# Rounding and scaling of the last four row tiles divided between VectorE and GpSimd, with a re-timed order, in a decoder layer on one core

## The chip, the cores and the metric

The kernel runs on one core of a Trainium2 chip. The metric is the device time of one execution in microseconds (us). One execution was also taken by the hardware profiler; its rows are what the prediction reads.

## What is computed

A pre-norm decoder layer on x (4 batches, 512 tokens, 128 channels), in fp32 except for the stacked query and key parts in bf16:

```python
x = x + attn(layernorm(x))        # 16 heads of 8, latent keys and values (32), rope, causal softmax, @ W_o
x = x + xattn(layernorm(x), ctx)  # 8 heads of 64 over 32 context rows, softmax, @ Wo + bo
x = x + ffn(layernorm(x))         # 128 -> 352 -> 128

def fp4_quant_dequant(x):         # blocks of 16 along the last dim
    scale = max(|xb|) / 6
    q = GRID[searchsorted(MID, |xb / scale|)] * sign(xb) * scale
def ffn(x):
    gate, y = fp4_linear(x, w_gate), fp4_linear(x, w_up)
    return fp4_linear(silu(gate) * y, w_down)      # fp4_linear quantises its input and its weight
```

What matters here is the quantisation. It is done for every row tile of 128 tokens twice: on the 128 channels that go into the feed-forward part (step names ending in x), and on the 352 hidden values (names ending in h).

## The kernel before

The 2048 tokens are 16 row tiles of 128, numbered 0 to 15; batch b holds tiles 4b to 4b+3. Attention runs in 24 slots (`SLOTS`): a batch, a group of four heads and a range of row tiles. What follows attention is done per row tile (and for tiles 0 to 11 in pairs, `GROUPS`), by a chain of steps over all engines: output projection and first residual (`x1`), statistics (`stats2`, `mv2`, `var2`, `rstd2`), cross-attention (`sim`, `xmax`, `xsh`, `xexp`, `xden`, `xrden`, `xprob`, `xo`), second residual `x2`, then the quantisation of x: `maxx` (largest magnitude per block), `recipx`, `normx` (multiply by the reciprocal), `magx` (ScalarE: a large multiple of the magnitude), `clampx` (a floor), `sumx` (add), `roundx` (subtract the large number again, which leaves the rounded value), `dqx` (multiply by the block's scale, which `var3`, `rstd3` and `scalex` made). TensorE transposes the result (`dqxT_mm`, L1763), ScalarE copies it (`dqxT`), and the feed-forward part follows: `gate` (L1771), `tanh`, `gated`, `up` (L1774), `hid`, and the same quantisation of hid: `maxh`, `reciph`, `normh`, `magh`, `clamph`, `sumh`, `roundh`, `dqh`; then `dqhT_mm` (L1779), `dqhT`, `down` (L1786), `outr` (L1446) and a store from SyncE's queue.

The order is not left to a scheduler. Tables (`SLOT_AT`, `ROW_AT`, `PROJECT_AT`, `SIDE_AT`, `WEIGHT_AT`, `SET_UP_AT`) give each step of each slot or tile a tick, and every engine's program is written by a loop over the ticks, in which it emits those steps that are its own. So the tables fix each engine's order; when an instruction runs is decided by semaphores. `hold` entries are matmuls whose results nobody reads (L1486).

Seven steps are shared between two engines by the list `SHARED`: `xprob` (L595), `normx` (L599), `roundx` and `roundh` (`round_off`, L579), `dqx` and `dqh` (`scale_back`, L584) and `normh` (L614). For tiles 0 to 11 they are in GpSimd's program, for tiles 12 to 15 (`TAIL_ROW` = 12) in VectorE's. At tile 12 the engine that takes a step over first waits until the other has finished that step for the tiles before. The helper's line is the same on either engine; other lines that the prediction names are L1184 (`clampx`, `clamph`), L1189 (`sumx`, `sumh`), L1417 (`gated`), L1425 (`hid`), L1389 (`x2`), L916 (`magx`, `magh`), L1080 (`xexp`), L1757 (`xo`), L767 (`var3`), L772 (`rstd2`, `rstd3`), L804 (`scalex`). The tile `space` holds many of the carved buffers, so a row names it for xprob, normx, magx, gated and others alike; 128 columns are a step on x, 352 a step on hid.

Of the kernel before, what the change touches and what calls it, by code (L numbers as in the profile page):

```python
# [1853 lines left out]
```

## Time and profile before

| | us |
|---|---|
| median of 3 runs (range) | 281.14 (280.35 to 282.89) |
| the profiled execution's own time | 281.89 |
| its span (first to last instruction) | 280.1 |
| VectorE busy in the span | 241.7 |
| TensorE busy | 250.5 |
| ScalarE busy | 192.7 |
| GpSimd busy | 179.8 |

The 1.8 us between the span and the profiled execution's own time lie around the program. Engines are called PE (TensorE), PEld (its weight loads), DVE (VectorE), ACT (ScalarE), POOL (GpSimd) and SP (SyncE) in rows. Instructions of one engine can overlap a little: the next one's start may lie before the recorded end of the one before.

### The profile page before, as it was taken

The numbers are of one execution on the slowest core, as the hardware profiler recorded it, in microseconds if no ns is written. First come the engines' busy times: TensorE is split into PE (matmuls) and PEld (weight loads), VectorE is DVE, ScalarE is ACT, GpSimd is POOL, SyncE is SP. The second block draws the span as 40 slices with busy tenths as digits, with TensorE's granted clock in tenths as the row PEclk, the third lists the DMA queues.
The fourth block names the chain that finished last, engine by engine and source line by source line (L and its number), as shares of the span: only waits on it lengthen the run. The fifth ranks groups of instructions, "written<-read, shape, count | busy, mean of one in ns | idle before, by whom it ended". The sixth has DMA issues, their size and how long they took to land.

```text
span 280.1 us, 7098 instructions
## 1 busy us (share of the span) xinstructions
PE 250.5 (89%) x2050; PEld 131.4 (47%) x2067; DVE 241.7 (86%) x954; ACT 192.7 (69%) x417; POOL 179.8 (64%) x341
## 2 busy tenths in 40 slices
PE   2998897989988888998899999989999999888885
PEld 1754564434334243442346446434545654555354
DVE  1459689589899868999999999999999978899994
ACT  5439969698885777388577788776678787545432
POOL 8969998499861325458773577776647896685100
PEclk9999999599999899999999999999999999999999
DMA  6920743463400353000264000000000000000001
GB/s 186 231 66 2 257 83 115 142 169 116 145 2 4 98 132 114 2 2 21 96 163 85 4 1 2 22 4 1 13 2 3 11 22 2 0 11 22 0 11 37
DMA packets 20157, 16.80 MB, mean 60 GB/s; under 512 B 1896, under 2 KB 19544, under 8 KB 20120
## 3 DMA queue, kind: packets, MB, share of 16 engines
q1 hardware_dynamic: 19592, 15.77, 20.3%
q10 hardware_dynamic: 528, 0.59, 0.7%
q8 instruction: 17, 0.28, 0.4%
q14 instruction: 20, 0.16, 0.2%
HBM read 8.83 MB, written 7.34 MB: 58 GB/s over the span
## 4 chain that ended last, share of the span: by engine, by line
PE 36%; DVE 22%; issue 16%; POOL 13%; ACT 8%; DMA 3%; SPq 1%; DVEq 0%; POOLq 0%; ACTq 0%
PE pvp L1691 9%; DVE summed L1297 7%; PE mxp L1643 4%; ACT probs L1044 4%; PE mxp L1542 3%; PE st L1676 3%; PE misc L1771 2%; POOL probs L781 2%; PE misc L1518 2%; DMA wq_in<-in_L_attn_W_q 2%; POOL turned L898 1%; PE misc L1740 1%; ACT turned L910 1%; POOL turned L555 1%; PE misc L1774 1%
## 5 line engine op out<-in xcount | busy, mean ns | idle before, releaser
L1297 DVE CUSTOM_DVE_ANT_0 summed<-mxp,causal 128x256 bf16<-128x256 f32 (+3 forms) x256 | 112.4, 482 | 10.7 <-PE mxp L1643 9.6
L1044 ACT ACTIVATE probs<-st 128x1024 f32<-128x1024 f32 (+2 forms) x80 | 70.9, 886 | 21.4 <-PE st L1676 19.2
L781 POOL TENSOR_SCALAR_AFFINE_SELECT probs<-probs 128x256 f32<-128x256 f32 x128 | 48.5, 409 | 36.2 <-ACT probs L1044 36.1
L1691 PE MATMUL pvp<-probs,va 128*32 128x256 f32 (+3 forms) x640 | 48.7, 399 | 0.4 <-POOL probs L781 0.2
L1643 PE MATMUL mxp<-ks,qs 48*128 48x256 bf16 (+3 forms) x256 | 34.7, 307 | 4.0 <-DVE rmax L1297 2.9
L910 ACT ACTIVATE space<-misc 128x256 f32<-128x256 f32 (+5 forms) x53 | 23.3, 443 | 15.4 <-PE misc L1779 6.2
L1676 PE MATMUL st<-qs,ks 50*128 50x256 bf16 (+3 forms) x264 | 28.7, 277 | 3.6 <-ACT probs L1044 2.3
L1643 PEld LDWEIGHTS mxp<-ks,qs 48*128 48x128 bf16 x256 | 11.1, 94 | 26.6 <-issue 11.8
L1691 PEld LDWEIGHTS pvp<-probs,va 128*32 128x32 f32 x640 | 15.1, 110 | 17.5 <-issue 10.7
L1297 DVE DVE_READ_ACCUMULATOR2_ANT rmax<- 128x1 f32 x256 | 21.0, 82 | 0.0
L1676 PEld LDWEIGHTS st<-qs,ks 50*128 50x128 bf16 x264 | 10.0, 94 | 22.2 <-ACT probs L1044 9.5
L772 POOL TENSOR_TENSOR rstd<-var,halfneg 128x2 f32<-128x2 f32 (+2 forms) x24 | 18.1, 756 | 1.9
L579 POOL TENSOR_TENSOR tanh<-tanh,space 128x352 f32<-128x352 f32 x12 | 11.2, 933 | 10.1 <-DVE tanh L1189 10.1
L1486 PE MATMUL pvp<-causal,identb 128*128 128x512 bf16 x49 | 15.8, 406 | 0.4 <-issue 0.2
L1044 ACT ACTIVATE probs<-misc 128x768 f32<-128x768 f32 (+2 forms) x16 | 13.2, 825 | 1.3 <-PE misc L1676 1.2
L1786 PE MATMUL misc<-wdT,space 128*128 128x128 f32 (+1 forms) x84 | 12.6, 286 | 1.3 <-ACT space L910 0.8
L1786 PEld LDWEIGHTS misc<-wdT,space 128*128 128x128 f32 (+1 forms) x84 | 10.6, 191 | 4.6 <-ACT space L910 2.2
L910 ACT ACTIVATE nrows<-mxp 8x256 bf16<-8x256 bf16 (+1 forms) x24 | 10.5, 436 | 2.5 <-PE mxp L1652 2.1
L1771 PE MATMUL misc<-wguT,space 128*128 128x352 f32 x28 | 11.6, 495 | 0.5 <-ACT space L910 0.2
L1774 PE MATMUL misc<-wguT,space 128*128 128x352 f32 x28 | 11.5, 493 | 0.5 <-DVE space L1417 0.5
L910 ACT ACTIVATE parts<-turned 128x512 bf16<-128x512 f32 x16 | 9.9, 625 | 1.9 <-POOL turned L555 1.4
L898 POOL TENSOR_TENSOR turned<-turned,sin 128x512 f32<-128x512 f32 x6 | 7.7, 1287 | 4.5 <-ACT turned L910 4.4
(261 smaller groups left out, 554.1 us busy)
## 6 DMA issues: line engine op xcount, KB each, us to landing
parts_dram<-parts SPq DMA_DIRECT2D x8, 384.0 KB, 2.5
qs<-parts_dram SPq DMA_DIRECT2D x14, 192.0 KB, 3.5
...
qs<-nrows SPq DMA_DIRECT2D x32, 2.0 KB
```

Of the source, the lines that this page charges most:

```text
L772: g.tensor_tensor(rstd, var, halfneg[:, 0:var.shape[1]], ALU.pow).then_inc(s["rstd" + name], 1)
L781: last = g.affine_select(out=m, in_=m, compare_op=ALU.is_ge, fill=0.0, base=0, pattern=[[0, 2], [1, P]], channel_multiplier=-1)
L910: return nc.scalar.activation(dst, src, ACT.Copy, scale=scale)
L1044: nc.scalar.activation(probs[n % 2][:, 2 * pair:2 * pair + 2, at:at + w], (st2, misc2)[SCORE_SIDE[FIRST_SCORE[n] + u]][:, :] .rearrange("p ...
L1297: last = v.tensor_tensor_reduce(out=summed[:, u % 2, e * w:(e + 1) * w], in0=mxp[u % 3][:, e * w:(e + 1) * w], in1=causal[:, S - w:S], sca ...
L1486: mm(banks[bank][:, :], identb[:, :], causal[:, :], start=True, stop=True)
L1643: last = mm(units[r][:, e * w:(e + 1) * w], qs[b % 2][rows, c, i * P:(i + 1) * P], ks[b % 2][rows, c, 0:w], start=True, stop=True)
L1676: last = mm(pair[r][:, at:at + w], ks[b % 2][rows, c, j * P:(j + 1) * P], qs[b % 2][rows, c, q0:q0 + w], start=True, stop=True)
L1691: last = mm(pvp[32 * i:32 * i + 32, q0:q0 + w], va[b % 2][:, j, GH * g + i, :], probs[n % 2][:, i, at:at + w], start=(j == 0 and n % SHARE ...
L1771: mm(m[:, 0:FF], dqxT[:, r, :], wguT[:, 0, :], start=True, stop=True).then_inc(s["gate_mm"], 1)
L1774: mm(m[:, 0:FF], dqxT[:, r, :], wguT[:, 1, :], start=True, stop=True).then_inc(s["up_mm"], 1)
L1786: last = mm(m[:, 0:DM], dqhT[0:w, k % R, c * P:(c + 1) * P], wdT[0:w, c, :], start=(c == 0), stop=(c == 2))
```

## The change

A second list, `MOVED`, takes three of the seven shared steps: only `xprob`, `normh` and `roundh` go over to VectorE at tile 12. The other four, `normx`, `roundx`, `dqx` and `dqh`, stay on GpSimd for all tiles. That is 16 instructions (four steps, four tiles) which leave VectorE's program and enter GpSimd's. All tick tables are written anew; the number of `hold` entries falls from 77 to 71, and the last tick from 1712 to 1706. The description also speaks of the first variance ahead of the selection matrices.

```diff
         SHARED = ("xprob", "normx", "roundx", "dqx", "normh", "roundh", "dqh")
+        MOVED = ("xprob", "normh", "roundh")
...
-            if k == TAIL_ROW:
+            if k == TAIL_ROW and step in MOVED:
                 wait(eng, step + "_d", n)
...
# GpSimd's program, rows() and row()
-                if step in SHARED and k < TAIL_ROW:
+                if step in SHARED and (k < TAIL_ROW or step not in MOVED):
...
# VectorE's program, rows() and row()
-                if step in SHARED and k >= TAIL_ROW:
+                if step in MOVED and k >= TAIL_ROW:
...
# one line of a table; PROJECT_AT["var"][0] = 15 and SET_UP_AT["select"] = [4, 23] stand in both kernels
-          "dqh": [721, 755, 941, 972, 1111, 1169, 1297, 1337, 1442, 1515, 1522, 1575, 1646, 1680, 1697, 1700],
+          "dqh": [722, 756, 938, 958, 1123, 1164, 1297, 1336, 1441, 1520, 1527, 1579, 1638, 1665, 1690, 1696],
```

What the new tables do is seen in the engines' programs. Lines of the kernel after are two or one lower than those of before (L584 is L582, L579 is L577, L599 is L598, L614 is L613, L767 is L766).

GpSimd before, where tiles 12 and 13 are prepared and tiles 9 to 11 are still in the hidden quantisation:

```order
L579 TENSOR_TENSOR tanh<-tanh,space 128x352
L614 TENSOR_TENSOR tanh<-hid,reciph 128x352
L804 TENSOR_TENSOR scalex<-maxx,rstd3 128x8
L767 TENSOR_SCALAR var3<-sums3 128x1
L772 TENSOR_TENSOR rstd3<-var3,halfneg 128x1
L579 TENSOR_TENSOR tanh<-tanh,space 128x352
L584 TENSOR_TENSOR tanh<-tanh,maxh 128x352 x2
L804 TENSOR_TENSOR scalex<-maxx,rstd3 128x8
```

The same place after:

```order
L598 TENSOR_TENSOR space<-x2,recipx 128x128
L613 TENSOR_TENSOR tanh<-hid,reciph 128x352
L803 TENSOR_TENSOR scalex<-maxx,rstd3 128x8
L766 TENSOR_SCALAR var3<-sums3 128x1
L577 TENSOR_TENSOR space<-space 128x128
L771 TENSOR_TENSOR rstd3<-var3,halfneg 128x1
L582 TENSOR_TENSOR space<-space,scalex 128x128
L598 TENSOR_TENSOR space<-x2,recipx 128x128
L577 TENSOR_TENSOR tanh<-tanh,space 128x352
L582 TENSOR_TENSOR tanh<-tanh,maxh 128x352 x2
```

Four instructions of 128 columns (`normx`, `roundx`, `dqx` of tile 12, `normx` of tile 13) stand ahead of `roundh` of tile 10 and the two `dqh` of tiles 9 and 10.

The end of GpSimd's program before:

```order
L579 TENSOR_TENSOR tanh<-tanh,space 128x352
L584 TENSOR_TENSOR tanh<-tanh,maxh 128x352
L767 TENSOR_SCALAR var3<-sums3 128x1
L772 TENSOR_TENSOR rstd3<-var3,halfneg 128x1
L804 TENSOR_TENSOR scalex<-maxx,rstd3 128x8
L767 TENSOR_SCALAR var3<-sums3 128x1
L772 TENSOR_TENSOR rstd3<-var3,halfneg 128x1
L804 TENSOR_TENSOR scalex<-maxx,rstd3 128x8
```

The end of GpSimd's program after:

```order
L577 TENSOR_TENSOR space<-space 128x128
L803 TENSOR_TENSOR scalex<-maxx,rstd3 128x8
L582 TENSOR_TENSOR space<-space,scalex 128x128
L598 TENSOR_TENSOR space<-x2,recipx 128x128
L766 TENSOR_SCALAR var3<-sums3 128x1
L771 TENSOR_TENSOR rstd3<-var3,halfneg 128x1
L803 TENSOR_TENSOR scalex<-maxx,rstd3 128x8
L577 TENSOR_TENSOR space<-space 128x128
L582 TENSOR_TENSOR space<-space,scalex 128x128
L582 TENSOR_TENSOR tanh<-tanh,maxh 128x352 x4
```

The x steps of tiles 14 and 15 and all four `dqh` of tiles 12 to 15 now end GpSimd's program; before, it ended with the last `scalex`.

The end of VectorE's program before (from `normh` of tiles 14 and 15):

```order
L614 TENSOR_TENSOR tanh<-hid,reciph 128x352 x2
L584 TENSOR_TENSOR tanh<-tanh,maxh 128x352
L1184 TENSOR_SCALAR space<-space 128x352
L1446 SCALAR_TENSOR_TENSOR space<-misc2,x2 128x128
L1189 SCALAR_TENSOR_TENSOR tanh<-tanh,space 128x352
L1184 TENSOR_SCALAR space<-space 128x352
L579 TENSOR_TENSOR tanh<-tanh,space 128x352
L1189 SCALAR_TENSOR_TENSOR tanh<-tanh,space 128x352
L584 TENSOR_TENSOR tanh<-tanh,maxh 128x352
L579 TENSOR_TENSOR tanh<-tanh,space 128x352
L584 TENSOR_TENSOR tanh<-tanh,maxh 128x352
L1446 SCALAR_TENSOR_TENSOR space<-misc2,x2 128x128
```

The same place after:

```order
L613 TENSOR_TENSOR tanh<-hid,reciph 128x352 x2
L1445 SCALAR_TENSOR_TENSOR space<-misc2,x2 128x128
L1183 TENSOR_SCALAR space<-space 128x352 x2
L1188 SCALAR_TENSOR_TENSOR tanh<-tanh,space 128x352 x2
L577 TENSOR_TENSOR tanh<-tanh,space 128x352 x2
L1445 SCALAR_TENSOR_TENSOR space<-misc2,x2 128x128
```

The three `dqh` are gone from VectorE, and the floor, the addition and the rounding of tiles 14 and 15 stand in pairs.

## Rows read from the trace of the kernel before

**Rows 1.** The page: busy time, share of the span, instructions.

```profile
PE 250.5 (89%) x2050; PEld 131.4 (47%) x2067; DVE 241.7 (86%) x954; ACT 192.7 (69%) x417; POOL 179.8 (64%) x341
```

**Rows 2.** Busy time in stretches: PE, PEld, DVE, ACT, POOL, then clock.

```profile
160.00:180.00 20.00, 19.70 (x187) 10.92 (x186) 19.53 (x92) 16.98 (x36) 15.29 (x31) 1.00 0.02 5
...
249.00:261.00 12.00, 10.38 (x53) 5.94 (x52) 11.49 (x46) 5.86 (x19) 7.76 (x16) 1.00 0.06 18
261.00:271.00 10.00, 9.13 (x41) 5.09 (x43) 9.86 (x29) 3.81 (x9) 0.00 (x0) 1.00 0.03 7
271.00:280.10 9.10, 5.80 (x36) 3.75 (x34) 5.38 (x15) 2.40 (x5) 0.00 (x0) 1.00 0.10 29
```

**Rows 3.** Groups by form, VectorE, 160 to 280 us: busy us, mean ns.

```profile
L584 DVE TENSOR_TENSOR tanh<-tanh,maxh 128x352 f32<-128x352 f32 x4 | 2.1, 519 | 0.0
L599 DVE TENSOR_TENSOR space<-x,recipx 128x128 f32<-128x128 f32 x4 | 1.5, 376 | 0.0
L584 DVE TENSOR_TENSOR space<-space,scalex 128x128 f32<-128x128 f32 x4 | 1.1, 282 | 0.0
L579 DVE TENSOR_TENSOR space<-space 128x128 f32<-128x128 f32 x4 | 1.1, 274 | 0.0
```

**Rows 4.** Groups by form, GpSimd, 160 to 280 us.

```profile
L579 POOL TENSOR_TENSOR tanh<-tanh,space 128x352 f32<-128x352 f32 x10 | 9.3, 934 | 8.6 <-DVE tanh L1189 8.6
L584 POOL TENSOR_TENSOR tanh<-tanh,maxh 128x352 f32<-128x352 f32 x10 | 8.0, 802 | 0.4
L579 POOL TENSOR_TENSOR space<-space 128x256 f32<-128x256 f32 x4 | 2.9, 724 | 1.0 <-DVE space L1189 1.0
L599 POOL TENSOR_TENSOR space<-x,recipx 128x256 f32<-128x256 f32 x4 | 2.5, 620 | 0.0
...
L804 POOL TENSOR_TENSOR scalex<-maxx,rstd 128x8 f32<-128x8 f32 x4 | 0.9, 220 | 0.2
```

**Rows 5.** Timeline, VectorE, 255 to 278 us: start, duration.

```profile
255.99 0.34 DVE L1389 SCALAR_TENSOR_TENSOR x<-space,mv,st 128x128 f32<-128x128 f32 x1
...
270.59 0.93 DVE L614 TENSOR_TENSOR tanh<-hid,reciph 128x352 f32<-128x352 f32 x2
...
273.94 0.52 DVE L584 TENSOR_TENSOR tanh<-tanh,maxh 128x352 f32<-128x352 f32 x1
274.37 0.52 DVE L579 TENSOR_TENSOR tanh<-tanh,space 128x352 f32<-128x352 f32 x1
274.93 0.53 DVE L584 TENSOR_TENSOR tanh<-tanh,maxh 128x352 f32<-128x352 f32 x1
...
277.67 0.35 DVE L1446 SCALAR_TENSOR_TENSOR space<-mxp,x 128x128 f32<-128x128 f32 x1 [0.56 <-PE mxp L1786]
```

**Rows 6.** Timeline, ScalarE, 252 to 272 us.

```profile
252.76 0.48 ACT L916 ACTIVATE space<-tanh 128x352 f32<-128x352 f32 x1
253.23 0.51 ACT L1080 ACTIVATE space<-space,rstd 128x256 f32<-128x256 f32 x1
...
271.11 0.93 ACT L916 ACTIVATE space<-tanh 128x352 f32<-128x352 f32 x2 [1.80 <-DVE tanh L614]
```

**Rows 7.** Timeline, GpSimd.

```profile
40.31 1.15 POOL L565 TENSOR_TENSOR parts<-turned,parts 128x512 bf16<-128x512 f32 x1
...
244.28 0.93 POOL L579 TENSOR_TENSOR tanh<-tanh,space 128x352 f32<-128x352 f32 x1
...
248.01 0.93 POOL L579 TENSOR_TENSOR tanh<-tanh,space 128x352 f32<-128x352 f32 x1 [0.60 <-DVE tanh L1189]
```

**Rows 8.** Timeline, VectorE, at the times of rows 7 and later.

```profile
40.60 0.89 DVE L1308 CAST nparts<-rmax 128x8 bf16<-128x8 f32 x1
...
244.87 0.48 DVE L599 TENSOR_TENSOR space<-x,recipx 128x128 f32<-128x128 f32 x1
...
259.97 0.28 DVE L599 TENSOR_TENSOR space<-x,recipx 128x128 f32<-128x128 f32 x1
```

**Rows 9.** Busy time and clock in a slow stretch, columns as rows 2.

```profile
48.50:54.40 5.90, 5.90 (x35) 3.33 (x36) 3.56 (x19) 3.36 (x17) 3.12 (x5) 0.50 0.38 134
```

More of the change, by code:

```diff
@@ new lines @@
+ROW_AT = {"attT_mm": [342, 593, 826, 871, 1134, 1210, 1296, 1359, 1486, 1489],
+          "attT": [348, 597, 830, 880, 1139, 1215, 1301, 1363, 1500, 1501],
+          "o_mm": [364, 606, 834, 885, 1147, 1220, 1305, 1370, 1507, 1510],
[7 rows of a table added]
+          "sim": [442, 646, 849, 921, 1196, 1241, 1398, 1429, 1529, 1540],
+          "xmax": [448, 652, 857, 926, 1201, 1249, 1403, 1433, 1538, 1547],
+          "xsh": [456, 657, 866, 930, 1204, 1254, 1405, 1435, 1541, 1554],
+          "xexp": [463, 671, 872, 936, 1209, 1262, 1409, 1438, 1546, 1560],
+          "xden": [471, 721, 886, 951, 1218, 1272, 1415, 1445, 1551, 1565],
+          "xrden": [476, 733, 893, 960, 1226, 1282, 1419, 1450, 1555, 1569],
+          "xprob": [480, 740, 896, 963, 1233, 1304, 1425, 1456, 1559, 1572],
+          "xprobT_mm": [488, 746, 907, 975, 1260, 1313, 1446, 1465, 1562, 1575],
+          "xprobT": [492, 751, 914, 980, 1274, 1318, 1451, 1469, 1566, 1582],
[5 rows of a table added]
+          "maxx": [551, 770, 971, 1018, 1324, 1349, 1468, 1485, 1580, 1597],
+          "recipx": [554, 772, 988, 1021, 1327, 1354, 1473, 1490, 1583, 1603],
+          "scalex": [555, 789, 1004, 1040, 1364, 1391, 1491, 1537, 1602, 1620],
+          "normx": [557, 776, 993, 1025, 1329, 1362, 1478, 1509, 1586, 1607],
+          "magx": [563, 786, 996, 1034, 1335, 1369, 1482, 1515, 1590, 1612],
+          "clampx": [578, 792, 1005, 1041, 1342, 1390, 1487, 1535, 1594, 1617],
+          "sumx": [594, 795, 1012, 1043, 1346, 1394, 1493, 1544, 1596, 1621],
+          "roundx": [599, 798, 1016, 1047, 1350, 1397, 1498, 1556, 1599, 1625],
+          "dqx": [602, 803, 1022, 1053, 1367, 1401, 1506, 1563, 1604, 1631],
+          "dqxT_mm": [609, 810, 1026, 1108, 1376, 1426, 1528, 1606, 1608, 1634],
+          "dqxT": [613, 814, 1031, 1114, 1382, 1431, 1531, 1609, 1616, 1637],
+          "gate": [619, 651, 824, 867, 1036, 1064, 1120, 1177, 1386, 1412, 1443, 1479, 1578, 1613, 1619, 1642],
+          "tanh": [624, 658, 828, 877, 1044, 1070, 1126, 1185, 1395, 1418, 1448, 1488, 1585, 1622, 1627, 1647],
+          "gated": [632, 670, 832, 884, 1048, 1074, 1133, 1191, 1399, 1422, 1452, 1497, 1589, 1626, 1632, 1649],
+          "up": [635, 674, 836, 900, 1052, 1079, 1207, 1236, 1402, 1434, 1459, 1513, 1593, 1630, 1635, 1653],
+          "hid": [641, 680, 841, 906, 1060, 1084, 1214, 1242, 1407, 1439, 1464, 1522, 1600, 1636, 1641, 1658],
+          "maxh": [647, 690, 870, 917, 1065, 1094, 1235, 1259, 1411, 1442, 1471, 1526, 1605, 1639, 1645, 1663],
+          "reciph": [655, 700, 878, 922, 1083, 1099, 1261, 1263, 1413, 1444, 1475, 1533, 1610, 1644, 1666, 1667],
+          "normh": [660, 704, 883, 924, 1092, 1104, 1264, 1270, 1416, 1447, 1481, 1549, 1614, 1648, 1668, 1671],
+          "magh": [689, 709, 890, 933, 1098, 1121, 1278, 1286, 1424, 1454, 1495, 1557, 1618, 1651, 1673, 1676],
+          "clamph": [708, 726, 913, 942, 1102, 1128, 1283, 1311, 1428, 1458, 1503, 1561, 1623, 1654, 1677, 1680],
+          "sumh": [711, 744, 929, 948, 1112, 1145, 1285, 1320, 1430, 1461, 1505, 1570, 1629, 1656, 1682, 1685],
+          "roundh": [714, 748, 932, 952, 1117, 1157, 1290, 1325, 1436, 1467, 1514, 1573, 1633, 1662, 1687, 1688],
+          "dqh": [722, 756, 938, 958, 1123, 1164, 1297, 1336, 1441, 1520, 1527, 1579, 1638, 1665, 1690, 1696],
+          "dqhT_mm": [727, 766, 949, 978, 1146, 1247, 1307, 1343, 1470, 1536, 1548, 1640, 1657, 1679, 1697, 1699],
+          "dqhT": [732, 771, 954, 986, 1150, 1251, 1312, 1351, 1476, 1542, 1552, 1643, 1660, 1683, 1698, 1701],
+          "down": [738, 799, 961, 1000, 1163, 1288, 1321, 1361, 1504, 1558, 1568, 1646, 1664, 1686, 1700, 1702],
+          "outr": [750, 805, 974, 1010, 1172, 1298, 1328, 1368, 1508, 1564, 1574, 1652, 1675, 1691, 1703, 1705],
+          "out": [754, 813, 977, 1020, 1175, 1302, 1331, 1373, 1512, 1567, 1576, 1655, 1678, 1694, 1704, 1706]}
@@ L208 @@
              "max": [33],
[L209 to L211 removed]
+             "scale": [50],
+             "recip": [59],
+             "norm": [62],
              "mag": [76],
@@ L609, in shared_row @@
             r = k % R
-            if k == TAIL_ROW:
+            if k == TAIL_ROW and step in MOVED:
                 wait(eng, step + "_d", k)
@@ L805, in rows @@
                                     ALU.mult).then_inc(s["scalex_d"], 1)
-                if step in SHARED and k < TAIL_ROW:
+                if step in SHARED and (k < TAIL_ROW or step not in MOVED):
                     shared_rows(pool, g, step, n)
             def row(step, k):
-                if step in SHARED and k < TAIL_ROW:
+                if step in SHARED and (k < TAIL_ROW or step not in MOVED):
                     shared_row(pool, g, step, k)
@@ L1410, in row @@
                 r = k % R
-                if step in SHARED and k >= TAIL_ROW:
+                if step in MOVED and k >= TAIL_ROW:
                     shared_row(dve, v, step, k)
```

158 lines of the change are left out of this document (57 added, 101 removed), and 107 rows, old and new, of tables (ROW_AT, SET_UP_AT, SLOT_AT).

## Prediction

> **What bounds the kernel now.** I read the page first: VectorE is busy 86% of the span and TensorE 89%, GpSimd 64% [rows 1]. An average says little about a change at the end, so I went on to the busy times in stretches. In 160 to 180 us VectorE is busy 19.53 of 20 us, as in the stretches around it. From 249 to 261 it is busy 11.49 of 12, from 261 to 271 even 9.86 of 10, and in that last stretch GpSimd does nothing at all [rows 2]. After 271 VectorE is busy 5.38 of 9.1: there the last two tiles run out their chains. So the last 30 us are VectorE's, down to about 271, and below that a chain of tile 15 sets the end: its `dqh` ends at 274.93 + 0.53 = 275.46, then transposes, a copy and the down projection lead to the last `outr` at 277.67 [rows 5], and the store ends the span at 280.1. The timeline of VectorE shows where an instruction that leaves gives time back: only where the next one does not wait for TensorE or ScalarE.
>
> **What leaves VectorE.** Sixteen instructions: `normx` 4 x 0.376, `roundx` 4 x 0.274, `dqx` 4 x 0.282, `dqh` 4 x 0.519 = 1.50 + 1.10 + 1.13 + 2.08 = 5.8 us busy [rows 3]. An instruction costs its queue less than its recorded length: the `dqh` at 273.94 lasts 0.52, but the next starts at 274.37, 0.43 later [rows 5]. With 0.09 taken off each, 5.8 - 1.4 = 4.4 us of queue time.
>
> **What enters GpSimd.** `dqh` on 352 columns is shown: 0.80. The 128-column forms are not; the nearest rows are 256 columns (0.72 for rounding, 0.62 for the multiplication) above, and the 8-column `scalex` (0.22) below [rows 4]. From 256 to 352 columns rounding grows by 0.210, so 128 columns fewer is 0.28 less: 0.44. The multiplications grow by 0.182 for the same 96 columns, so 0.62 - 0.24 = 0.38. I take 0.44 and 0.38. A step done by GpSimd between two VectorE steps also needs two hand-overs; I allow 0.08 for each. All of it on the path would be 4 x (0.38 + 0.44 + 0.38 + 0.80) + 32 x 0.08 = 8.0 + 2.6 = 10.6 us against 4.4 saved; none of it on the path is the other end, minus 4.4. The order decides between them, so I walk it in three stretches.
>
> **Stretch A, up to `x2` of tile 14 (before at 255.99 [rows 5]).** Five of the sixteen lie here (`normx`, `roundx`, `dqx` of tile 12, `normx`, `roundx` of tile 13): 2 x 0.376 + 2 x 0.274 + 0.282 - 5 x 0.09 = 1.1 us of queue time. I count none of it as gain: `x2` of tile 14 needs its `xo` matmuls, and these follow ScalarE's copies, which follow the exponentials, not VectorE's queue. And GpSimd gets later here: the order puts four of the new instructions (0.38 + 0.44 + 0.38 + 0.38 = 1.6) ahead of `roundh` of tile 10, before which GpSimd idled for 0.60 [rows 7]. So everything behind, `normh` of tile 11 among it, comes 1.0 us later. Behind that `normh` waits ScalarE's `magh` of tile 11, before at 252.76, and queued behind it in ScalarE's program stands `xexp` of tile 15, before at 253.23 [rows 6]; VectorE then waits for `clamph` of tile 11. `xexp` of tile 14 stands ahead of both and is not held. Cost to `x2` of tile 14: 0.2 us, between -0.2 (VectorE's freed time reaches it) and +1.0 (all of GpSimd's delay does).
>
> **Stretch B, from there to `normh` of tile 14 (before at 270.59 [rows 5]).** Eight of the sixteen lie here: `dqx` of tile 13, three x steps each of tiles 14 and 15, `dqh` of tile 12: 3 x 0.282 + 2 x 0.376 + 2 x 0.274 + 0.519 - 8 x 0.09 = 1.95 us of queue time, in the one stretch in which VectorE has no gap and GpSimd has nothing to do [rows 2]. Against it stands the longer chain of tile 15: `normx` is no longer than the 0.376 it had, `roundx` adds 0.17, `dqx` 0.10, and six hand-overs 0.48, together 0.75. Before, that chain stood in VectorE's queue behind other tiles' work, so I take this as hidden by the other tiles' `gated`, `hid` and `maxh`; without that cover it costs its 0.75. The shared access of the two engines costs something as well. `normx` of tile 12 took 0.48 while GpSimd's rounding (244.28, 0.93 long) ran, and 0.28 for tile 15 at 259.97 [rows 7, 8]: 0.20 for one meeting. With three such meetings in the stretch I charge 0.65. Gain 1.95 - 0.65 = 1.3 us, between 0.5 and 1.95.
>
> **Stretch C, from `normh` of tile 14 to the last `dqh`.** Before: 275.46 - 270.59 = 4.87 us. After, with that start as zero: the two `normh` are followed by ScalarE's two `magh`, the second of which ends at 271.11 + 0.93 - 270.59 = 1.45 [rows 5, 6]. Then `clamph` of tile 15 (1.5), the two `sumh` from about 1.75, the two `roundh` from 2.6 at a pitch of 0.43, so the first ends at about 3.1 and the second at 3.55; `dqh` of tile 14 on GpSimd from 3.2 to 4.0 and of tile 15 from 4.0 to 4.8. That is 0.1 less than 4.87; if the first `dqh` can't run beside the second `roundh` it starts at 3.6, and the end is 5.2, 0.3 more. I take +0.1. The 1.3 us of queue time saved here (three `dqh`) are paid back in full by two `dqh` in series on GpSimd at 0.80 each.
>
> **Nothing for the rest.** The first variance is not moved: its tick and those of the selection matrices are the same, and GpSimd's program is the same in its first hundred instructions. In the set-up VectorE takes `cos` before `sin` of side 0, both waiting for the same matmul; ScalarE takes one batch's normalisation ahead of a part's copy; the loads of batches 2 and 3 of x swap. I cost these at nothing: the step that uses each waits behind other work in VectorE's queue. In the middle, neighbours change places on all engines; as VectorE is at 98% there [rows 2] and does the same instructions, this can win little. The part has no row that prices it; I take 0, and as bound 1.5 us on either side, as far as B at most gives.
>
> **Sum.** +0.2 - 1.3 + 0.1 + 0 = -1.0 us, against the profiled execution's own 281.89 (span 280.1 and 1.8 around it): 280.9. That execution lies 0.75 above the median of 281.14, so by the median 280.1.
>
> **Rivals.**
>
> 1. *GpSimd holds VectorE.* A `CAST` of 8 columns at 40.60 took 0.89 us and ended at 41.49, while GpSimd ran an instruction from 40.31 to 41.46 [rows 7, 8]. So a VectorE instruction can be held until GpSimd's ends. In the last 25 us ten or so GpSimd instructions (seven of about 0.4, four of 0.8, 6.0 us together) come where before there were nearly none. If VectorE is held for half of that, it loses 3.0 us where I charge 0.65: -1.0 + 2.35 = +1.35, so 282.5, slower. It decides from 1.65 us of holding in VectorE's timeline after 250. For it: the two rows. Against it: many of VectorE's instructions read TensorE's results (`gated`, `hid`, `x2`) or reduce one tile, and the one meeting of rows 7 and 8 in this part cost 0.20.
> The Trainium skill, in "SBUF — State Buffer", section "Who interferes with whom", says that the port pair which VectorE and GpSimd share is an exclusive lock. By that rule each meeting would cost VectorE the rest of GpSimd's instruction, and the trace agrees in the `CAST` of 0.89 us [rows 8]; taken for every moved instruction, it gives this rival's time.
>
> 2. *All of VectorE's freed time is won where it is bound*, in B and C: -1.95 - 1.3 = -3.25, 277.9. For it: no gaps in 261 to 271 [rows 2]. Against it: C's chain is counted out above.
>
> 3. *A slow clock at the end.* From 48.5 to 54.4 us TensorE was granted 0.50 of full speed (1.2 instead of 2.4 GHz) though busy throughout [rows 9]; six `hold` matmuls fewer might bring a second such stretch where TensorE's steps are on the path. After 271 it is busy 5.80 us at full speed [rows 2], about half of it on the path; at half the clock these 2.9 us take twice as long: 280.1 + 2.9 = 283.0. Against it: at the end the new tables keep 13 `hold` matmuls after `gate` of tile 15.
>
> 4. *The new order elsewhere* shifts the 240 us before the tail by 1.5 us, either way: 278.6 or 281.6. Nothing in the rows speaks for a sign. To it belongs that the variance part does nothing, which costs nothing.
>
> **Chances.** Forecast 0.55, rival 1 0.20, rival 2 0.08, rival 3 0.06, rival 4 0.11. The time is the forecast's, 280.1. The favourable ends of A, B and C are -0.2 - 1.95 - 0.1 = -2.25 against the -1.0 taken: 278.9; the unfavourable ones are +1.0 - 0.5 + 0.3 = +0.8: 281.9. With something of the bound of the rest, and up to rival 1, the range is 278.6 to 282.6; left out are rivals 2 and 3. A measurement of this kernel tells about 1% (2.8 us) from no change. Faster by over 1% (below 278.3) needs rival 2 or a lucky rival 4: 0.11. Slower by over 1% (above 283.95) needs rival 1 or 3 at more than their price: 0.07. Within: 0.82.
>
> **What would show it.** Right, if in the profile after: VectorE busy is 5 to 6 us less and GpSimd's 8 more, with GpSimd busy between 256 and 275; the 128-column forms on GpSimd last 0.35 to 0.5 us; `x2` of tile 14 comes within 0.5 us of where it was; `normh` of tile 14 comes 0.8 to 1.5 us earlier; and from there to the end of the last `dqh` it is still 4.7 to 5.2 us. Wrong in B, if VectorE shows gaps there that end on GpSimd (the chain of tile 15 uncovered) or `clamph`, `sumh` and `normh` much longer than before (rival 1). Wrong in the rest, if tile 12's first `maxx` is already off by more than 1 us, or the granted clock falls after 250.

## The result, and the profile after

The kernel after takes 278.09 us (median of 20 runs, 274.26 to 280.95), the kernel before 281.12 (20 runs, 277.17 to 283.16). The ratio is 0.9888, with a 95% interval of 0.9856 to 0.992: 3.1 us less, between 2.2 and 4.0. The forecast was 280.1, with 278.6 to 282.6 as its range, so it was 2.0 us too high, and the result lies 0.5 below the range. The comparison leaves out executions that are over 1.5% slower than the fastest of the same kernel, so a ratio can say more than the two medians.

The profiled execution of the kernel after took 276.78 us with a span of 275.0. The page, the row that answers to [rows 1]:

```profile
PE 246.0 (89%) x2046; PEld 129.1 (47%) x2061; DVE 235.0 (85%) x938; ACT 192.0 (70%) x417; POOL 188.5 (69%) x357
```

VectorE is busy 6.7 us less than before and GpSimd 8.7 more. The sixteen instructions account for some 5.8 us of VectorE's 6.7 (recorded length); the other 0.9 are one sign that something else changed.

The first place to look is where the two profiles part. The programs have the same 256 `max` steps on VectorE (L1297 before, L1296 after), so I use the starts of some of them as marks. The 103rd starts at 109.02 before and 106.56 after, the 253rd at 220.91 and 216.58, and the last `outr` at 277.67 and 272.64. So of the 5.03 us between the two profiles, 2.46 have arisen ahead of 109 us, 1.87 between 109 and 221, and 0.70 in the tail behind it.

How firm is each of these? The experiments below have many profiles with the same order. In each of the four that keep the order of before from 109 to 221 us (e2, e3, e8, e16), this stretch takes 111.88 to 111.93 (111.89 in before); in the kernel after and the three others that have its order there (e1, e4, e7), 110.00 to 110.06. It repeats within 0.06 us, though whole executions of one kernel differ by several us. What differs between executions of one order lies ahead of 109 us, and the windows show the largest part of it. Columns as in [rows 2]; the kernel with the old order and the new division (e2 below), where before had the slow stretch of [rows 9]:

```profile
48.50:54.40 5.90, 4.99 (x46) 2.40 (x47) 4.27 (x23) 5.63 (x24) 4.36 (x7) 1.00 0.40 136
```

The order there is that of before, but here TensorE was granted its full clock (1.00, 2.4 GHz; in [rows 9] 0.50, 1.2 GHz) and ran 46 matmuls where before ran 35. This execution is 2.87 us ahead of before at 63.7 us, and between 2.8 and 3.0 ahead from there until the tail. So the 2.46 us are no evidence for the change by themselves, and two profiles can't be subtracted. Marks behind the disturbed part can.

The order changes between 65 and 109 us as well, and the marks price that too. From the 41st to the 81st `max` step (63.74 and 91.57 us in before) before takes 27.83 us, the kernel after 27.77, and e4 and e7, with the new order there, 27.86. In two others with the new order, e1 and e6, it takes 28.9; there TensorE waits 1.0 to 1.1 us for a load. From the 81st to the 103rd, the profiles in which the granted clock is 1.00 throughout take 15.99 us with the old order (e5, e11, e13, e16) and 15.88 with the new (e1, the only one); the others, in which it falls, take 17.2 to 18.6. So this part of the order is worth about 0.1 us.

### The profile page after: what moved, and what is told of

Its sections match the earlier page's. It is cut to its first block, busy times and chain, and to the rows that moved or that the text cites. A ratio compares the mean times of both kernels' runs of the same rounds, so it can differ in the third digit from the quotient of the medians.

```text
span 275.0 us, 7086 instructions
## 1 busy us (share of the span) xinstructions
PE 246.0 (89%) x2046; PEld 129.1 (47%) x2061; DVE 235.0 (85%) x938; ACT 192.0 (70%) x417; POOL 188.5 (69%) x357
## 4 chain that ended last, share of the span: by engine, by line
PE 33%; DVE 19%; POOL 18%; issue 14%; ACT 8%; DMA 4%; SPq 1%; DVEq 0%; POOLq 0%; ACTq 0%
PE pvp L1690 8%; DVE summed L1296 7%; ACT probs L1043 4%; PE mxp L1642 4%; PE st L1675 3%; DMA qs<-nrows 3%; POOL probs L780 2%; PE misc L1770 2%; PE mxp L1541 2%; POOL tanh L577 2%; POOL tanh L582 2%; DMA wq_in<-in_L_attn_W_q 2%; POOL rstd L771 1%; POOL turned L897 1%; POOL turned L553 1%
## 5 line engine op out<-in xcount | busy, mean ns | idle before, releaser
L1296 DVE CUSTOM_DVE_ANT_0 summed<-mxp,causal 128x256 bf16<-128x256 f32 (+3 forms) x256 | 112.4, 483 | 8.3 <-PE mxp L1642 7.8
L1690 PE MATMUL pvp<-probs,va 128*32 128x256 f32 (+3 forms) x640 | 47.9, 395 | 1.0 <-POOL probs L780 0.7
L1675 PE MATMUL st<-qs,ks 50*128 50x256 bf16 (+3 forms) x264 | 28.9, 279 | 3.2 <-ACT probs L1043 1.7
L1296 DVE DVE_READ_ACCUMULATOR2_ANT rmax<- 128x1 f32 x256 | 21.1, 82 | 0.0
L582 POOL TENSOR_TENSOR tanh<-tanh,maxh 128x352 f32<-128x352 f32 x16 | 12.7, 799 | 8.6 <-DVE tanh L577 7.8
L577 POOL TENSOR_TENSOR tanh<-tanh,space 128x352 f32<-128x352 f32 x12 | 11.3, 941 | 6.5 <-DVE tanh L1188 6.4
L1485 PE MATMUL pvp<-causal,identb 128*128 128x512 bf16 x45 | 14.7, 409 | 0.3 <-issue 0.2
L577 POOL TENSOR_TENSOR space<-space 128x256 f32<-128x256 f32 (+2 forms) x11 | 9.1, 824 | 4.4 <-DVE space L1188 4.2
```

Of the source, the lines that this page charges most:

```text
L577: ops.tensor_tensor(norm, norm, mag, ALU.subtract).then_inc(s[round_name], 1)
L582: ops.tensor_tensor(blocks(dst), blocks(norm), spread(scale, BLK), ALU.mult).then_inc(s[dq_name], 1)
L1296: last = v.tensor_tensor_reduce(out=summed[:, u % 2, e * w:(e + 1) * w], in0=mxp[u % 3][:, e * w:(e + 1) * w], in1=causal[:, S - w:S], sca ...
L1675: last = mm(pair[r][:, at:at + w], ks[b % 2][rows, c, j * P:(j + 1) * P], qs[b % 2][rows, c, q0:q0 + w], start=True, stop=True)
L1690: last = mm(pvp[32 * i:32 * i + 32, q0:q0 + w], va[b % 2][:, j, GH * g + i, :], probs[n % 2][:, i, at:at + w], start=(j == 0 and n % SHARE ...
```

## Experiments

### Where the gain lies: parts of the order, and the division by itself

The tables of one kernel can be joined to those of the other at a tick at which both have done the same steps. e3 takes the start (to tick 330, about 65 us) from after, e4 takes only that from before, e1 and e2 exchange the division.

```diff
 # e1: the kernel after
-        MOVED = ("xprob", "normh", "roundh")
+        MOVED = SHARED
 # e2: the kernel after, with all six tables, HOLD_BANK and END of before
 # e3: the kernel before; steps with ticks under 330 in the order of after, the rest of before
 # e4: the kernel after; steps with ticks under 330 in the order of before, the rest of after
```

> The kernel after with all seven shared steps handed to VectorE at tile 12, as before; its order tables stay. Theory O (the tail's division is worth what I forecast, about 1 us net): some 279.1 us, 1.0 above the 278.1 of the kernel after, and the first 230 us as in the profile after. Rival M (the new order was timed for the division and without it VectorE is late everywhere in the tail): 281 or more. Rival S (the gain is all in the first 60 us): 278.1, no change against the kernel after.

> The order tables of the kernel before, with only the division changed (normx, roundx, dqx, dqh of tiles 12 to 15 on GpSimd). Theory O: 280.1 us, 1.0 below before. Rival M (without its own order the division puts GpSimd's 0.80 us dqh and the hand-overs on the path): 281 to 283, no faster than before. Rival S: 281.1.

> The kernel before, with the part of the order up to tick 330 (about the first 65 us) taken from the kernel after; the rest of the order and the division as before. Theory S (in the two profiles 3.3 us of the 5.1 arise before 65 us, by the order of the set-up: cos ahead of sin and what follows from it): 278 to 279 us. Rival C (those 3.3 us are TensorE's clock, which falls in other places from one execution to the next whatever the order): 281.1, same as before, and the profile shows the first max step of slot 0 where either profile had it, by chance. Theory O: 281.1.

> The kernel after, with the part of the order up to tick 330 taken from the kernel before; middle, tail and division as after. Theory S: 281 us, the gain gone. Rival C and theory O: 278.1, the gain kept.

Measured against before (95% interval in brackets): e1 0.9913 (0.9873 to 0.9953), e2 1.0016 (0.9974 to 1.0059), e3 0.9983 (0.9944 to 1.0023), e4 0.9888 (0.9848 to 0.9927). The start brings nothing that can be measured, and without it the gain is all there; theory S fell, and with it my first reading of the two profiles. The division alone brings nothing either. Most of the gain is in the order even without the division (e1), and by e4 it lies behind tick 330. So the middle was split from the tail at tick 1410 (about 231 us), and then the middle once more:

```diff
 # e7: the kernel before; order of after from tick 330 to 1410 only
 # e8: the kernel before up to tick 1410; order and division of after from there
 # e11: the kernel before; order of after from tick 610 to 1220 only
 # e16: as e8, with MOVED = SHARED
```

> The kernel before; only the order from tick 330 to 1410 (about 65 to 231 us) is that of the kernel after. Tail, its division and start as before. Theory L and the two profiles: about 1.6 us less between 107 and 205 us, together 279.0 to 279.5 us; the copies at 135 and 181 us take 0.17. Rival T (the gain needs the new tail): 280.9.

> The kernel before up to tick 1410; from there (about 231 us) the order and the division of the kernel after. My forecast's own terms A, B and C: 1.0 us less than before, 279.9. Read from the two profiles the tail gives 0.7: 280.2. Rival T (all of the gain is in the tail): 278. Rival M (division costs): 281.5 or more.

> The kernel before with the order of the kernel after from tick 610 to 1220 only (about 121 to 193 us). By the stretches of the profile with the order of 330 to 1410 (1.03 us between 121 and 137, 0.81 between 166 and 193) this part holds 1.6 of the 1.8 us of the middle: 279.2 to 279.5 us; if what stands ahead of it and behind it in order matters too, less, 280.3.

> The kernel before up to tick 1410, from there the order of the kernel after, but all seven shared steps on VectorE from tile 12 on. In the profiles the way from the max step at 220.91 us of before to the last outr is 56.76 us in before, 55.96 with order and division (e8), 58.00 with the division alone (e2), 57.49 in e1 (this tail behind the new middle). If order and division only pay together, this run shows 57.2 to 57.6; if the order of the tail alone were the gain, 56.0 to 56.3.

e7: 0.9859 (0.9806 to 0.9912), e8: 0.997 (0.9939 to 1.0), e11: 0.9909 (0.9864 to 0.9955). The middle alone makes a kernel faster, the tail alone gives 0.3%, with 1.0 at the edge of its interval. The ratio of e7 stands on four executions and would mean 4.0 us; its marks, further down, show 1.83 between 109 and 221 us, and the medians of all its executions (279.79 and 281.27) 1.5. Sizes are therefore taken from marks. e16 was run once with a profile, so it is read by its marks.

The tail, from the 253rd `max` step to the last `outr`, cut as the prediction cut it (A to `x2` of tile 14, B to `normh` of tile 14, C to the last `outr`; starts from the timeline of VectorE, in us):

| | order of the tail | division | A | B | C | sum | against before |
|---|---|---|---|---|---|---|---|
| before | old | old | 35.08 | 14.60 | 7.08 | 56.76 | |
| e2 | old | new | 35.65 | 15.02 | 7.33 | 58.00 | +1.24 |
| e16 | new | old | 35.63 | 14.78 | 6.92 | 57.33 | +0.57 |
| e8 | new | new | 35.41 | 13.34 | 7.21 | 55.96 | -0.80 |
| after | new | new | 35.51 | 13.34 | 7.21 | 56.06 | -0.70 |
| e7 (new middle) | old | old | 35.25 | 14.61 | 7.08 | 56.94 | +0.18 |
| e1 (new middle) | new | old | 35.77 | 14.78 | 6.93 | 57.48 | +0.72 |

Each half of the change alone makes the tail slower; only both together are faster, by 0.7 to 0.8 us against before. Behind the new middle it is the same: against e7, the order alone (e1) costs 0.54 and both together (after) gain 0.88. Each half also lengthens VectorE instructions that run beside GpSimd's. In e16, `normx` of tile 12 starts 0.30 us behind GpSimd's rounding and ends 0.14 behind it; in e2, `sumh` of 352 columns meets GpSimd's `roundx` (244.49, 0.46 long):

```profile
245.54 0.93 POOL L536 TENSOR_TENSOR tanh<-tanh,space 128x352 f32<-128x352 f32 x1 [1.04 <-DVE tanh L1147]
...
245.84 0.77 DVE L557 TENSOR_TENSOR space<-x,recipx 128x128 f32<-128x128 f32 x1
```

```profile
244.55 0.78 DVE L1147 SCALAR_TENSOR_TENSOR tanh<-tanh,space 128x352 f32<-128x352 f32 x1
```

The forms take 0.28 and 0.52 undisturbed. How much of the +0.57 and +1.24 such meetings make up, no run separates.

### What the new order does in the middle

The busy times of the stretch in which the order of the middle matters, before (106 to 205 us) and after (103.65 to 200.70, the same 425 instructions of VectorE):

```profile
106.00:205.00 99.00, 92.97 (x819) 44.88 (x825) 96.14 (x425) 72.31 (x133) 64.35 (x127) 1.00 0.14 38
```

```profile
103.65:200.70 97.05, 92.36 (x819) 44.23 (x824) 94.52 (x425) 71.99 (x133) 64.52 (x127) 1.00 0.14 38
```

The third pair is VectorE. It has 0.33 us less idle time, but 1.62 us less *busy* time, with the same number of instructions: some of them got shorter. The groups by form name one kind, the copy of `rmax` into `nparts` in bf16, once per slot. Before:

```profile
L1308 DVE CAST nparts<-rmax 128x8 bf16<-128x8 f32 x6 | 1.6, 275 | 0.1
...
L1308 DVE CAST nparts<-rmax 128x16 bf16<-128x16 f32 x6 | 1.6, 269 | 0.1
```

After:

```profile
L1307 DVE CAST nparts<-rmax 128x16 bf16<-128x16 f32 x6 | 1.0, 167 | 0.1
...
L1307 DVE CAST nparts<-rmax 128x8 bf16<-128x8 f32 x6 | 0.9, 147 | 0.0
```

The 13 copies between 109 and 221 us last 3.42 us in all before, and 2.03 after. The longest, in the timelines of GpSimd and VectorE before:

```profile
134.41 0.94 POOL L579 TENSOR_TENSOR tanh<-tanh,space 128x352 f32<-128x352 f32 x1 [0.49 <-DVE tanh L1189]
135.43 0.79 POOL L584 TENSOR_TENSOR tanh<-tanh,maxh 128x352 f32<-128x352 f32 x1
...
135.51 0.73 DVE L1308 CAST nparts<-rmax 128x16 bf16<-128x16 f32 x1
136.27 0.18 DVE L1313 TENSOR_TENSOR nparts<-rmax,nparts 128x16 bf16<-128x16 f32 x1
```

And the same place after:

```profile
132.05 0.94 POOL L577 TENSOR_TENSOR tanh<-tanh,space 128x352 f32<-128x352 f32 x1 [0.85 <-DVE tanh L1188]
133.07 0.82 POOL L582 TENSOR_TENSOR tanh<-tanh,maxh 128x352 f32<-128x352 f32 x1
...
132.85 0.17 DVE L1307 CAST nparts<-rmax 128x16 bf16<-128x16 f32 x1
133.06 0.18 DVE L1312 TENSOR_TENSOR nparts<-rmax,nparts 128x16 bf16<-128x16 f32 x1
```

Before, the copy starts 0.08 us behind the start of GpSimd's `dqh` and ends with it (135.51 + 0.73 = 136.24, 135.43 + 0.79 = 136.22). After, it starts 0.22 us ahead of it and takes 0.17. It is the same hold as at 40.60 us [rows 7, 8], and the page counts it as busy time. The Trainium skill says of the port pair that the two engines share ("SBUF — State Buffer", section "Who interferes with whom") that whoever issues first gets it for the whole instruction. The two timelines agree: 0.73 us where GpSimd was first, 0.17 where VectorE was.

Is this the gain, or only a sign of it? Eight kernels ask that.

```diff
 # e5 (kernel before), e6 (kernel after): the copy in another form
-v.tensor_copy(nparts[:, n % 2, tiles, :, 0, :], rmax[:, n % 2, tiles, :, :])
+v.tensor_reduce(nparts[:, n % 2, tiles, :, 0, :], rmax[:, n % 2, tiles, :, :].unsqueeze(4), axis=AX.X, op=ALU.max)
 # e13 (before), e14 (after): also the subtraction behind it
-v.tensor_tensor(nparts[.., 1, :], rmax[..], nparts[.., 0, :], ALU.subtract)
+v.scalar_tensor_tensor(nparts[.., 1, :], rmax[..], 1.0, nparts[.., 0, :], ALU.mult, ALU.subtract)
 # e9: before, rsum of slot 13 from tick 975 to behind 984, att from 981 to behind 998 (e12: e9 and e5)
 # e10: before, xden of the second group from tick 720 to just ahead of 716, where the copy stands
 # e15: after, clamph of tile 1 from tick 726 to just ahead of 718, where the copy stands
```

> The kernel before with one instruction per slot in another form: the copy of rmax into nparts in bf16 (VectorE, L1308) as a TENSOR_REDUCE over an axis of length 1, same result, same place in the order. In the profile before the copy at 135.51 took 0.73 us instead of 0.14 to 0.17 and ended with GpSimd's instruction, the one at 181.38 took 0.50; in the profile after the same two took 0.17 each. Theory L (the gain of the middle is that the new order happens to let these copies miss GpSimd's instructions): if the reduce form is not held, the twelve of 106 to 205 us last about 0.17 and the kernel takes 1.0 to 1.5 us less than before: 279.4 to 279.9. Rival P (the gain is work placed better, the long copies are only a symptom, or the reduce form is held as well): 280.9, as before.

> The kernel after with the same copy as a TENSOR_REDUCE. Theory L: in the middle nothing is left to win, since no copy after 65 us was held there; only the copies before 65 us (0.62, 0.32, 0.28, 0.78) can give some tenths: 277.7 to 278.1. Rival P: 278.1.

> The kernel before with one move in VectorE's program at 175 us: rsum of one slot (RECIPROCAL, L1328) behind the four 128-column max steps instead of ahead of them, and att (L1339) behind four more, as in the kernel after. Read within the profile, against the same steps of before: theory W (the middle's gain beside the held copies is a wait of this kind: the max step is late because VectorE's own earlier max steps, and with them TensorE's next group, stood behind rsum and att): the stretch from 169.9 to 180.4 us is about 0.4 to 0.5 us shorter, and everything behind it too. Rival V (VectorE is busy 98% there and the same work only changes places): 0 to 0.1 us.

> The kernel before with one swap at 135.5 us: xden (0.68 us) ahead of the bf16 copy of rmax (L1308) instead of behind its two steps. The copy then starts at about 136.1, when GpSimd's dqh (135.43 to 136.22) is nearly over. Theory L: the copy takes 0.15 to 0.25 us instead of 0.73, and what is behind it comes 0.3 to 0.5 us earlier (0.38 where the copy was made a reduction). Rival P: the time is lost elsewhere, since nparts and TensorE's next step come later: 0 us.

> The kernel before with the move of e9 and the copies as reductions together. If both mechanisms stand and add up: 0.5 us (copies, as in the profile of e5 between 109 and 221 us) and 0.4 (the wait), about 0.9 to 1.0 us less in that stretch; if they share one cause, 0.5.

> The kernel before with the copy of rmax (L1308) as a TENSOR_REDUCE and the subtraction behind it (L1313) as a SCALAR_TENSOR_TENSOR: same results, same places in the order. In e5, where only the copy was changed, the subtraction at 134.18 took 0.52 and ended at 134.70 with GpSimd's instruction (133.89 + 0.79). Theory L (a held pair; with the copy free the hold moves to the subtraction): now neither is held, and the stretch from 109 to 221 us, 111.89 in before and 111.37 in e5, takes 110.6 to 111.0. Were it the whole of the new order's gain: 110.1. Rival Q (the rest of the gain is VectorE's idle time before steps that wait for TensorE, which the forms don't touch): 111.3 or more.

> The kernel after with both forms changed. Theory L: its stretch from 109 to 221 us in before's count (110.02) stays within 0.1, since nothing is held there any more; the holds ahead of 65 us go (copies 0.62, 0.32, 0.78), which may give up to 1 us where VectorE is on the path: 277.3 to 278.1 us.

> The kernel after with one swap at 132.85 us: clampx or clamph of 352 columns (TENSOR_SCALAR, L1183, 0.34 us, before at 133.75) ahead of the bf16 copy instead of behind the subtraction and xden. The work is the same; but the copy then starts about 0.27 us later, when GpSimd has begun the dqh that it started at 133.07. Theory L (a hold is what the new order avoids): the copy ends with GpSimd's dqh, takes 0.6 to 0.8 instead of 0.17, and all that follows is 0.4 to 0.6 us later (121 to 137 us in before's count: 15.8 to 16.0 instead of 15.41). Rival P: 0 to 0.1 us.

Time between marks (the 103rd, 127th, 145th, 184th, 229th, 241st and 253rd `max` step, which start at 109.02, 120.94, 137.39, 165.60, 193.07, 204.41 and 220.91 us before), in us:

| | 109-121 | 121-137 | 137-166 | 166-193 | 193-204 | 204-221 | sum |
|---|---|---|---|---|---|---|---|
| before | 11.92 | 16.45 | 28.21 | 27.47 | 11.34 | 16.50 | 111.89 |
| e9, rsum and att later | 11.92 | 16.45 | 28.22 | 27.44 | 11.34 | 16.49 | 111.86 |
| e5, copy as a reduction | 11.93 | 16.07 | 28.24 | 27.29 | 11.34 | 16.50 | 111.37 |
| e12, both of these | 11.92 | 16.07 | 28.24 | 27.29 | 11.34 | 16.50 | 111.36 |
| e13, both forms | 11.93 | 16.07 | 28.23 | 27.30 | 11.34 | 16.49 | 111.36 |
| e10, xden ahead | 11.92 | 15.68 | 28.45 | 27.50 | 11.34 | 16.49 | 111.38 |
| e11, order of 610 to 1220 | 11.93 | 15.43 | 28.48 | 26.66 | 11.39 | 16.28 | 110.17 |
| e7, order of 330 to 1410 | 12.04 | 15.42 | 28.49 | 26.66 | 11.39 | 16.06 | 110.06 |
| after | 12.04 | 15.41 | 28.48 | 26.63 | 11.38 | 16.08 | 110.02 |
| e6, after with the copy as a reduction | 12.04 | 15.41 | 28.48 | 26.65 | 11.37 | 16.08 | 110.03 |
| e14, after with both forms | 12.04 | 15.42 | 28.48 | 26.65 | 11.36 | 16.09 | 110.04 |
| e15, after with one swap | 12.03 | 16.00 | 28.48 | 26.64 | 11.39 | 16.06 | 110.60 |

Against before in whole executions: e5 0.995 (0.9912 to 0.9989), e12 0.9978 (0.9939 to 1.0017), e13 0.9962 (0.992 to 1.0005), e6 0.987 (0.9804 to 0.9936), e14 0.9823 (0.9761 to 0.9886). The first three agree with the 0.5 us of their marks (0.998). The ratios of e6 and e14 stand on three and two executions and are not to be told from the kernel after; their marks are its own. e9, e10 and e15 were run once each and are read by their marks.

**e5** gives 0.5 us and not the 1.0 to 1.5 expected. Its timelines at the same place say why:

```profile
133.89 0.79 POOL L584 TENSOR_TENSOR tanh<-tanh,maxh 128x352 f32<-128x352 f32 x1
...
133.98 0.17 DVE L1308 TENSOR_REDUCE nparts<-rmax 128x16 bf16<-128x16 f32 x1
134.18 0.52 DVE L1313 TENSOR_TENSOR nparts<-rmax,nparts 128x16 bf16<-128x16 f32 x1
134.63 0.67 DVE L1375 TENSOR_REDUCE xden<-space 128x16 f32<-128x512 f32 x1
```

The reduction runs in 0.17 us beside GpSimd's instruction, and the subtraction behind it is held in its place: 134.18 + 0.52 = 134.70, and GpSimd's ends at 133.89 + 0.79 = 134.68. **e13** was to free the subtraction too, and did not; a SCALAR_TENSOR_TENSOR with two operands in SBUF is held the same way:

```profile
133.69 0.79 POOL L584 TENSOR_TENSOR tanh<-tanh,maxh 128x352 f32<-128x352 f32 x1
...
133.79 0.17 DVE L1308 TENSOR_REDUCE nparts<-rmax 128x16 bf16<-128x16 f32 x1
133.99 0.52 DVE L1313 SCALAR_TENSOR_TENSOR nparts<-rmax,nparts 128x16 bf16<-128x16 f32 x1
```

So e13 repeats e5 (111.36, where 110.6 to 111.0 was expected) and does not price the holds. **e10** moves work of 0.6 us ahead of the copy, which then starts when the `dqh` is nearly over:

```profile
136.50 0.79 POOL L541 TENSOR_TENSOR tanh<-tanh,maxh 128x352 f32<-128x352 f32 x1
...
136.47 0.68 DVE L1332 TENSOR_REDUCE xden<-space 128x16 f32<-128x512 f32 x1
137.07 0.25 DVE L1265 CAST nparts<-rmax 128x16 bf16<-128x16 f32 x1
```

It takes 0.25, again to the end of GpSimd's instruction (137.32 and 137.29). The stretch to 137 us is 0.77 shorter: the copy takes 0.48 less, and the floor step behind it (L1184), which took 0.50 at 136.96 in before, takes 0.34 here. 0.24 is given back in the next stretch, so 0.51 is left by 221 us. The subtraction's result, which TensorE needs, comes no earlier than before, which fits with not all that follows gaining. **e15** is the reverse test, in the kernel after: one floor step ahead of the copy, and nothing else:

```profile
131.80 0.79 POOL L541 TENSOR_TENSOR tanh<-tanh,maxh 128x352 f32<-128x352 f32 x1
...
131.47 0.45 DVE L1142 TENSOR_SCALAR space<-space 128x352 f32<-128x352 f32 x1
131.85 0.77 DVE L1266 CAST nparts<-rmax 128x16 bf16<-128x16 f32 x1
132.65 0.18 DVE L1271 TENSOR_TENSOR nparts<-rmax,nparts 128x16 bf16<-128x16 f32 x1
```

Now the copy starts 0.05 us behind the start of GpSimd's `dqh`, takes 0.77 and ends with it (132.62 and 132.59). The stretch grows from 15.41 to 16.00, and nothing of these 0.59 us comes back by 221 us. One step moved by a few places costs 0.6 us; such moves the prediction held to be worth nothing. **e9** moved two steps where VectorE waits in before:

```profile
176.49 0.17 DVE L1313 TENSOR_TENSOR nparts<-rmax,nparts 128x8 bf16<-128x8 f32 x1
176.98 0.42 DVE L1297 CUSTOM_DVE_ANT_0 summed<-mxp,causal 128x256 bf16<-128x256 f32 x1 [0.33 <-DVE nparts L1313]
```

It gained 0.03 us of these 0.33, and nothing on top of the reductions in e12 (111.36 against 111.37 in e5): theory W fell. **e14** shows that where no copy is held any more, other forms win nothing (110.04 against 110.02).

What is shown, then: the order of ticks 610 to 1220 carries 1.72 us (e11) of the 1.83 that the middle has (e7), and one hold, worth 0.5 us where it is taken out of the old order (e10) and 0.6 where it is put into the new (e15), makes up about half of the 1.04 between 121 and 137 us. What is only argued: that the holds of the next three copies, which are gone too, explain the 0.84 between 166 and 193. In before:

```profile
181.38 0.50 DVE L1308 CAST nparts<-rmax 128x8 bf16<-128x8 f32 x1
...
186.65 0.32 DVE L1308 CAST nparts<-rmax 128x8 bf16<-128x8 f32 x1
...
191.75 0.29 DVE L1308 CAST nparts<-rmax 128x8 bf16<-128x8 f32 x1
```

By recorded durations the 13 copies are 1.39 us shorter, and VectorE's idle time over the marks is 0.4 less (2.65 us before, 2.24 in e7), together 1.8. But this sum is no account. In e5 the three copies above take 0.16, 0.15 and 0.16, 0.64 us less, and the stretch is only 0.18 shorter. And the new order holds other instructions there; two floor steps in the kernel after, of forms that take 0.34 (137.44 in e10) and 0.27 (226.97 in after) elsewhere:

```profile
166.53 0.46 DVE L1183 TENSOR_SCALAR space<-space 128x352 f32<-128x352 f32 x1
...
175.08 0.51 DVE L1183 TENSOR_SCALAR space<-space 128x256 f32<-128x256 f32 x1
```

No run separates a hold from the placement around it there. That part stays open.

## The tail in the profile after

From `x2` to `normh` of tile 14, and from there to where the last `dqh` ended, before:

```profile
255.99:270.59 14.60, 13.03 (x57) 6.83 (x59) 14.06 (x47) 6.28 (x19) 2.76 (x7) 1.00 0.04 11
270.59:275.46 4.87, 4.09 (x22) 2.17 (x21) 4.84 (x14) 1.79 (x4) 0.00 (x0) 1.00 0.05 13
```

The first of these after (252.09 is its `x2` of tile 14, 265.43 its `normh`):

```profile
252.09:265.43 13.34, 11.81 (x51) 6.18 (x52) 12.35 (x39) 6.02 (x18) 7.61 (x16) 1.00 0.04 12
```

VectorE has eight instructions fewer and is busy 1.71 us less; its idle time rises from 0.54 to 0.99. The timelines of VectorE and GpSimd after show the new wait and the meetings (answering to [rows 5] and [rows 7]):

```profile
253.61 0.52 DVE L1416 SCALAR_TENSOR_TENSOR space<-tanh,misc 128x352 f32<-128x352 f32 x1 [0.54 <-ACT tanh L1111]
...
258.49 0.52 DVE L1188 SCALAR_TENSOR_TENSOR tanh<-tanh,space 128x352 f32<-128x352 f32 x1
...
265.43 0.96 DVE L613 TENSOR_TENSOR tanh<-hid,reciph 128x352 f32<-128x352 f32 x2
...
272.64 0.35 DVE L1445 SCALAR_TENSOR_TENSOR space<-mxp,x 128x128 f32<-128x128 f32 x1 [0.39 <-PE mxp L1785]
```

```profile
255.72 0.40 POOL L582 TENSOR_TENSOR space<-space,scalex 128x128 f32<-128x128 f32 x1
...
257.78 0.57 POOL L577 TENSOR_TENSOR space<-space 128x128 f32<-128x128 f32 x1
258.50 0.77 POOL L582 TENSOR_TENSOR space<-space,scalex 128x128 f32<-128x128 f32 x1
...
268.68 1.74 POOL L582 TENSOR_TENSOR tanh<-tanh,maxh 128x352 f32<-128x352 f32 x2 [3.11 <-DVE tanh L577]
```

At 258.50 GpSimd starts `dqx` of tile 15 0.01 us behind VectorE's addition and takes 0.77, where the same form took 0.40 at 255.72: here GpSimd is the one that is held, and `normx` of tile 15 (VectorE's, 0.28 in [rows 8], now GpSimd's) and the rest of its chain are hidden. No VectorE instruction of this stretch is longer than its form is elsewhere in the tail. Ahead of it, in stretch A, there are such; two of the floors, with the GpSimd instructions that they end behind:

```profile
221.28 0.79 POOL L582 TENSOR_TENSOR tanh<-tanh,maxh 128x352 f32<-128x352 f32 x1
...
241.17 0.78 POOL L613 TENSOR_TENSOR tanh<-hid,reciph 128x352 f32<-128x352 f32 x1
```

```profile
221.49 0.73 DVE L1183 TENSOR_SCALAR space<-space 128x256 f32<-128x256 f32 x1
...
241.59 0.45 DVE L1183 TENSOR_SCALAR space<-space 128x128 f32<-128x128 f32 x1 [0.16 <-ACT space L915]
```

They end at 222.22 and 242.04, GpSimd's at 222.07 and 241.95; the forms take 0.27 and 0.22 where nothing holds them. The first stands in the new order of the middle too, the second comes with the new tail (0.44 in e8).

The new forms on GpSimd over the four tiles:

```profile
L577 POOL TENSOR_TENSOR space<-space 128x128 f32<-128x128 f32 x4 | 2.1, 533 | 0.4 <-DVE space L1188 0.3
L582 POOL TENSOR_TENSOR space<-space,scalex 128x128 f32<-128x128 f32 x4 | 2.0, 504 | 0.4
L598 POOL TENSOR_TENSOR space<-x,recipx 128x128 f32<-128x128 f32 x4 | 1.6, 398 | 0.0
```

## Why the prediction was wrong

- **Nothing for the rest: 0, between -1.5 and +1.5.** This is the step that failed. It measured -1.8 us (1.87 in the kernel after, 1.83 in e7), outside its own bound. The reason given, that VectorE is 98% busy there and does the same instructions, took busy time for work. 1.4 us of recorded busy time was copies standing held, and which neighbour stands ahead of a copy decides whether it is (e15: 0.59 us for one step moved). What the other holds are worth, and with them about half of the 1.8, stays open. The row that shows the mechanism was among my own [rows 7, 8]; I asked what it would do in the tail, where the moved instructions are, and not what it was already doing in the 240 us whose order changes as well.
- **Stretch A, +0.2.** It measured +0.43 in the kernel after and +0.33 in e8: within its bounds of -0.2 and +1.0. The reason given, GpSimd's delay by way of `magh` of tile 11 and `xexp` of tile 15, no run tested; the trace shows held floors there (221.49, 241.59), which the prediction did not charge in this stretch. In e7, with the tail of before, A is already 0.17 longer.
- **Stretch B, -1.3.** It measured -1.26, but its inner terms did not come out: the 0.65 charged for holding VectorE was 0, VectorE is busy 1.71 less rather than 1.95, and waits 0.45 more. That the sum came out is luck: the errors cancel. GpSimd's forms were mis-sized as well, 0.53 and 0.50 against 0.44 and 0.38, without a cost that shows.
- **Stretch C, +0.1.** It measured +0.12 to the end of the last `dqh` (268.68 + 1.74 - 265.43 = 4.99 against 4.87) and +0.13 to the last `outr`, as forecast.
- **The start, 0.** e3 (0.9983) and e4 (0.9888, as the kernel after) bear it out within their intervals.
- **The sum.** A, B, C and the middle give 0.43 - 1.26 + 0.13 - 1.87 = -2.57 us by the marks, in the measured interval of -2.2 to -4.0. With the middle at 0 it would have been -0.7 where I had -1.0.
- **Rival 1, GpSimd holds VectorE.** The mechanism is real, and over the whole its sign was the other way: in the middle the new order takes away more held time than it adds. In the tail it holds VectorE in stretch A (0.45 for 0.22 at 241.59), and after 250 us, where 1.65 us of holding would have decided for this rival, I find none. By the Trainium skill's rule in "SBUF — State Buffer", section "Who interferes with whom", each meeting is decided by who issues first; the trace agrees in both directions, 0.73 us against 0.17 for a VectorE copy, 0.77 against 0.40 for GpSimd's `dqx`.
- **Rival 4, the order elsewhere**, is where the time went, with a price larger than I gave it and a chance of 0.11. Rival 2 (all of B and C won) and rival 3 (a slow clock at the end, 2.9 us) did not come: the granted clock is 1.00 from 252.09 to 265.43 in the row above, and C, behind it, took 0.13 more than before and not 2.9.
- **The division itself**: neither half of the change pays alone in the tail (+1.24 and +0.57); the prediction summed both and so had the size, but did not foresee that each alone is a loss.
